# Row tiles outside and weight blocks inside in the second half of each expert's down projection

## The edit

In the second half of every expert's down projections the loop over row tiles becomes the outer one. TensorE first waits for all four blocks, then finishes one row tile after the other. The signal `dnb`, which told that a block was used up, is left to the first half; all four slots of the second half come free on `dn`, the last row tile's. The transposes of the next expert's gathered tile 4 and the list product take new places between the row tiles. A wait is added in a branch that these inputs don't enter.

```diff
         def wait_block(b):
             ve, i = divmod(b, 24)
             if i < 16:
                 p.wait_ge(S["up"], 64 * ve + 4 * i + 4)
-            elif (i - 16) % 4 < 3:
-                p.wait_ge(S["dnb"], 6 * ve + 3 * ((i - 16) // 4) + (i - 16) % 4 + 1)
+            elif i < 19:
+                p.wait_ge(S["dnb"], 3 * ve + i - 15)
             else:
-                p.wait_ge(S["dn"], 10 * ve + 5 * ((i - 16) // 4) + 5)
+                p.wait_ge(S["dn"], 10 * ve + (5 if i == 19 else 10))
...
+        def second_half(ve, r0, r1):
+            for q8 in range(4, 8):
+                t.wait_ge(*w_done(24 * ve + 16 + q8))
+            for r in range(r0, r1):
+                ps = down_bank(1, r)
+                if r:
+                    t.wait_ge(S["eva"], 8 * ve + r)
+                for f in range(NF):
+                    w = wblk(24 * ve + 20 + f // 8)[:, 512 * (f % 8):512 * (f % 8) + 512]
+                    if r < 4:
+                        q = mm(ps[:, :], ht3[:, f, 128 * r:128 * r + 128], w, f == 0, f == 31)
+                    else:
+                        q = mm(ps[64 * (f % 2):64 * (f % 2) + 64, :], ht3[:, f, 512:576], w, f < 2, f >= 30)
+                q.then_inc(S["dn"], 1)
...
-            for q8 in range(8):
+            for q8 in range(4):
                 down_block(e, q8)
-                if q8 < 5 and e + 1 < E:
+                if e + 1 < E:
                     transposes(e + 1, q8)
-                if q8 == 6 and e + 2 < E:
-                    lists(e + 3, 11)
+            second_half(e, 0, 1)
+            if e + 1 < E:
+                transposes(e + 1, 4)
+            second_half(e, 1, 4)
+            if e + 2 < E:
+                lists(e + 3, 11)
+            second_half(e, 4, 5)
```

More of the change, by code:

```diff
@@ L264, in sync_prog @@
         with s.If(more > 0):
+            s.wait_ge(S["gn"], 5 * NVE)
             s.dma_start(out=GX[:, 4096:4096 + NFAR], in_=d_fm).then_inc(S["fm_ld"], 16)
@@ L1351, in tensor_prog @@
                     up_unit(ve, u, regs[E])
-                for q8 in range(8):
+                for q8 in range(4):
                     down_block(ve, q8)
+                second_half(ve, 0, 5)
             for c in range(NFAR):
```

## The computation

```python
xn = _layernorm(x)                       # x: 1 x 16384 x 1024
x = x + long_convolution(xn) + moe(xn)   # the convolution is done as a scan over 128-row tiles
# moe, 8 experts, top 2, F = 4096:
for e in range(E):
    w_tok = mult1 * (idx[:, 0] == e) + mult2 * (idx[:, 1] == e)
    h = silu(x @ w1[e].T) * (x @ w3[e].T)
    out = out + w_tok[:, None] * (h @ w2[e].T)
```

## Baseline

| | |
|---|---|
| time, median (lowest to highest) | 1804.21 us (1798.3 to 1859.82) |
| profiled execution: time, span of its slowest core | 1795.8 us, 1794.0 us |
| spans of the eight cores | 1774.1 to 1794.0 us |
| busy: PE, PEld, DVE, ACT, POOL | 87%, 60%, 41%, 22%, 16% |
| DMA queue 0 (weight blocks, gathers, scatters) | 247.48 MB, 82.3% of 16 engines' span |
| DMA queue 1 | 40.41 MB, 7.9% |
| weight blocks loaded | 192 |
| granted TensorE clock, mean by core | 0.93 to 0.943 |

### One profiled run, no edit

How to read it: one execution, slowest core, us unless ns; L and a number is a source line. 1 busy time by engine, 2 the same in 40 slices (tenths; PEclk the granted TensorE clock), 3 DMA queues, 4 the chain that set the end, 5 groups by cost and what they waited for, 6 DMA issues and landing times.

```text
span 1794.0 us, 28086 instructions; the slowest of 8 cores (1774.1 to 1794.0 us)
## 1 busy us (share of the span) xinstructions
PE 1555.7 (87%) x11665; PEld 1085.0 (60%) x11674; DVE 738.7 (41%) x1663; ACT 388.2 (22%) x727; POOL 286.6 (16%) x337
## 2 busy tenths in 40 slices
PE   2535568999999969997999599996999999999994
PEld 0323457568855856475754578465874778468842
DVE  6531337238823645155722477234751522012200
ACT  0020112312331212122231122311231222212200
POOL 0000000141003200230002301041102300130003
PEclk7657789999999989998999899998999999999997
DMA  7099996999999998899999989899987999899854
GB/s 223 20 197 201 185 201 131 194 155 210 191 179 163 195 178 162 143 170 178 165 155 146 181 151 172 151 153 188 167 151 135 169 181 172 132 163 163 144 90 55
DMA packets 54184, 289.77 MB, mean 162 GB/s; under 512 B 6945, under 2 KB 6945, under 8 KB 28706
## 3 DMA queue, kind: packets, MB, share of 16 engines
q0 software_dynamic: 45696, 247.48, 82.3%
q1 hardware_dynamic: 8354, 40.41, 7.9%
HBM read 461.94 MB, written 35.65 MB: 277 GB/s over the span
## 4 chain that ended last, share of the span: by engine, by line
PE 73%; DMA 11%; issue 7%; DVE 4%; POOL 2%; DVEq 2%; ACT 0%; PEldq 0%; ACTq 0%; PEld 0%; POOLq 0%
PE PSF L1125 72%; DMA XROW<-x_shift 6%; DMA RING<-w_blocks 2%; POOL out L322 1%; DMA GX<-x_shift,IDX 1%; PE PSF L1206 1%; DMA out<-XH 1%; DMA out<-STG,IDX 1%; POOL GX L304 0%; DVE HT L880 0%; DVEq L809 0%; DVEq L561 0%; DVE BST L559 0%; DVE LAM L524 0%; PEldq L1176 0%
## 5 line engine op out<-in xcount | busy, mean ns | idle before, releaser
L1125 PE MATMUL PSF<-XETA,RING 128*128 128x256 bf16 (+1 forms) x4096 | 475.6, 280 | 62.4 <-DVE HT L880 57.9
L1125 PE MATMUL PSF<-RING,HT 128*128 128x512 bf16 (+1 forms) x2560 | 514.7, 380 | 0.0
L1125 PEld LDWEIGHTS PSF<-XETA,RING 128*128 128x128 bf16 x4096 | 407.4, 101 | 135.4 <-DVE HT L880 36.8
L1125 PE MATMUL PSF<-XETB,RING 128*128 128x256 bf16 (+1 forms) x4096 | 462.5, 275 | 1.0 <-issue 0.5
L1125 PEld LDWEIGHTS PSF<-XETB,RING 128*128 128x128 bf16 x4096 | 399.3, 98 | 70.2 <-issue 10.2
L880 DVE TENSOR_TENSOR HT<-SIL,PSF 128x256 bf16<-128x256 bf16 (+1 forms) x512 | 230.3, 454 | 414.8 <-ACT SIL L428 398.7
L1125 PEld LDWEIGHTS PSF<-RING,HT 128*128 128x128 bf16 (+1 forms) x2560 | 220.4, 100 | 273.6 <-issue 33.3
L428 ACT ACTIVATE SIL<-PSF 128x256 bf16<-128x256 f32 (+1 forms) x512 | 208.5, 411 | 768.7 <-PE PSF L1125 767.9
L286 POOL DMA_DIRECT2D RING<-w_blocks x192 | 112.7, 591 | 1358.0 <-PE PSF L1125 1315.4
L543 DVE COPY FOLD<-PSF 64x512 f32<-64x512 f32 x16 | 11.1, 693 | 350.4 <-PE PSF L1125 342.6
L322 POOL DMA_INDIRECT out<-STG,IDX x80 | 127.4, 1593 | 64.4 <-issue 40.3
(11 more groups left out here) (249 smaller groups left out, 757.8 us busy)
## 6 DMA issues: line engine op xcount, KB each, us to landing
RING<-w_blocks POOLq DMA_DIRECT2D x192, 1024.0 KB, 13.8
XROW<-x_shift SPq DMA_DIRECT2D x42, 512.0 KB, 13.4
out<-x_shift SPq DMA_DIRECT2D x16, 512.0 KB, 18.3
out<-XH POOLq DMA_DIRECT2D x16, 512.0 KB, 12.4
HT<-x_ownT SPq DMA_DIRECT2D x2, 2048.0 KB, 13.2
GX<-x_ownT SPq DMA_DIRECT2D x1, 2048.0 KB, 20.5
RING<-x_ownT SPq DMA_DIRECT2D x1, 2048.0 KB, 27.6
out<-STG,IDX POOLq DMA_INDIRECT x80, 11.0
```

Source lines behind the costliest of these rows:

```text
L1125: return t.matmul(o, l, r, start=first, stop=last, skip_group_check=True)
```

## A guess before measuring

TensorE was taken to set the time, with the DMA engines almost as full. From 1804 us, 19 us times 7 boundaries (133 us) plus 14 us of tail gave 1950 us; predicted 1945 us, range 1885 to 2000 us.

## Measured

New time over old: 1.0908, so slower.

| | before | after |
|---|---|---|
| median of the measured executions | 1832.01 us | 1959.73 us |
| ratio, 95% interval | | 1.0908 [1.0878, 1.0937] |
| span of the profiled execution | 1794.0 us | 1958.6 us |

The kernel became 9.1% slower.

What follows compares the result with a forecast made beforehand.

Steps and rivals of the forecast that it cites:

- The DMA engines lie idle for about 17 us per expert: Second half of each expert's down projections: only two freed slots can be filled, 15 us of loading in some 32 us.
- The late scatter holds up the next expert's first banks, some 20 us of TensorE idle at seven boundaries: After an expert's last product, evictions wait for the first half's scatter: up unit 0 some 15 us, unit 2 24 us later.
- The pause gives the DMA engines the time to regain what the ring lost, so both together cost only 19 us per boundary: At seven expert boundaries: TensorE's idle time lets weight loading catch up, so the costs don't add fully; 133 us in all.
- the ring's loss: Weight slots in the second half: all four come free only at its end, leaving DMA engines idle about 17 us per expert.
- 14 us more in the tail: End of the kernel, after the last expert: both scatters now follow each other, adding 14 us.
- Nothing saves time: At the boundary between experts: there was no wait to remove, so the change gains 0 us.
- The other side: not slower if the pause only replaced the wait at the eighteenth unit: Boundary idling replaces that 18.98 us wait, DMA keeps pace, scatter lands early: about 1815 us; chance 0.04 for within 2%.

Runs made afterwards that it cites:

- its control: The kernel before with the first-half scatter issued behind block 19 instead of 20: ratio 0.9974; with block loads halved too, 1726.19 us.

## Afterwards

### Why the prediction was right, and where its sum was off

The prediction was 1945 us, with a range of 1885 to 2000 us and 0.94 for slower; measured were 1959.73 us and 9.1% more than before. The main cause of the loss is double: two things that used to be let go in the course of the second half of an expert's down projections, up to 24 us before its end, are now let go at its end. One is the four weight slots: with these alone freed together the kernel took 5.2% longer (1884.01 us, ratio 1.0522). The other is the issue of the first half's scatter, which stands behind the wait for such a slot: with it alone moved late the kernel took 1891.53 and 1901.69 us, about 6% more. With both it is 9.1%. The new order of the loops had by itself no part in it that the times can show: the changed kernel with the scatter put back early took 1.0571 [1.0514, 1.0628] of the time before, and the old loops with the slots freed together and the same early scatter 1.0522 [1.0466, 1.0579]. The trace of the changed kernel has one wait of TensorE that belongs to that order, 5.72 us for having all four blocks before a second half begins.

Point by point:

- *The DMA engines lie idle for about 17 us per expert.* Right in kind, too small: the windows show a share of 0.05, 0.00 and 0.14 over 30 us at one boundary between experts, so about 28 us, and 25 to 28 us at four others. The prediction counted two loads within the second half, which starts at 1023.23 us; the first of them had been issued at 1014.70 us already, so that only one remained.
- *The late scatter holds up the next expert's first banks, some 20 us of TensorE idle at seven boundaries.* The mechanism was right: after the last product come a load issue, the scatter, its landing and the eviction, and the trace shows seven waits of TensorE for ScalarE's eviction where there were none. The term was mis-sized: 90.4 us for these and 4.3 us for VectorE's tile, together 94.7 us, so 13.5 us each. At the boundary looked at, the third unit started 21.8 us after the last product where 24 were counted, and two units and a scan step of the convolution lay between. The 2.2 us are mostly the scatter issues: the prediction took 2.4 us for each from the totals of a whole run (64.4 us idle in front of 80 of them), but 39 of those 64.4 us were two single waits, of 24.0 and 15.1 us; one behind the other they go out every 1.9 us.
- *The pause gives the DMA engines the time to regain what the ring lost, so both together cost only 19 us per boundary.* This is the step that failed, though two errors offset each other in the sum. The 19 us are less than the 21 us that it gave to the pause alone (20 us idle and 1 us at a lower clock), so the ring's loss was counted as nothing, inside a pause that was taken too long. Measured were 22.1 us per boundary: 164.6 us of growth less 10.1 us in the tail, over seven. The overlap is only partial: 5.2% and about 6% alone would make some 11% together, and 9.1% were measured, so around 2% of the span, some 40 us, is shared. That the number came out so near is luck in part. The sharing itself is real: without the pause TensorE's waits for block loads are 26.9 us, with it 8.4 us.
- *Where the ring's loss would show.* The prediction named no place. With the slots alone freed together the span grew by 89.3 us (1794.0 to 1883.3), but TensorE's waits for block loads only by 22.5 us (2.6 to 25.1); those put down to "issue" grew by 38.4 us and those for VectorE's products by 21.1 us. So most of it comes by a detour: loads issued in a burst on DMA engines that are full elsewhere (shares around 1.0) stand ahead of the next scatter; GpSimd waits for that scatter before it issues the scan's add to the output (68.6 us in all, against 9.4 before); ScalarE waits for the add to free its buffer; and TensorE's wait at the scan step behind an expert's eighteenth unit grows, at one expert from 18.98 to 28.08 us. When every block load was cut to half its bytes, the same common release cost 0.6% instead of 5.5% against its control, with the hole in the loading still there.
- *14 us more in the tail.* Measured 10.1 us: from the last product to the end of the span 22.5 us before (1771.5 to 1794.0) and 32.6 us after (1926.0 to 1958.6).
- *Nothing saves time.* Right. TensorE had no wait at the boundary or in the second half before that a new order could remove. The waits for VectorE's products (57.9 us before) stayed, 65.4 us after; one of them alone grew from 3.41 to 12.02 us.
- *The other side: not slower if the pause only replaced the wait at the eighteenth unit.* It did not: that wait depends on adds and scatters that come after the boundary, and it grew (26.61 us at one expert) beside the pause instead of shrinking.

The added parts nearly make up the growth of the span of 164.6 us: 94.7 us for evictions, 32.8 us more "issue" (97.5 less 64.7), 7.5 us more behind VectorE's products, 5.8 us more for block loads, 9.5 us more busy time of TensorE, a part of it at the lower clock behind a wait (behind the one of 26.61 us a 512-column product took 0.63 us, where it took 0.38 us at full clock; from 1120 us on, within that wait, the granted clock was 0.50), and 10.1 us of tail: 160.4 us.

What stays open: the overlap was worked out from ratios and has no interval, since for the kernel with only the late scatter there are but two times to compare. A version of the changed loops that frees each slot within the last row tile wasn't tried.

### What to carry to other kernels

Before a loop order is changed, list what each of its signals releases, also behind other engines' fixed order: here one wait for a weight slot stood in front of a scatter, and that scatter in front of a buffer and seven boundaries, some 105 us for one line's place. Where the loads nearly fill the DMA engines (queue 0 was busy 82.3% of the span here), count a hole in the refilling of a ring as lost time, even if every block still arrives before it is needed: here the hole came back as a backlog, and small transfers issued behind it paid. Look for such a loss not only at the waits for the loads but at the waits for scatters and adds, and test it with fewer bytes.

### What the runs showed of the hardware

What half-size loads did was unexpected, they hid the hole almost wholly: with queue 0 at 52.0% of the span, 20 us almost without loading at a boundary and a burst of four loads behind them cost 12 us in the whole kernel (1738.08 against 1726.19 us), where at full size, with 76.4%, the spans of the two kernels were 1883.3 and 1781.5 us. A block load had a median of 18.7 us from issue to landing when the slots were freed together at full size, 14.3 us when they were freed one by one, and 6.9 us against 5.9 us at half size. The rows of the pages at full size (KB each, median us from issue to landing), slots together:

```profile
RING<-w_blocks POOLq DMA_DIRECT2D x192, 1024.0 KB, 18.7
```

One by one:

```profile
RING<-w_blocks POOLq DMA_DIRECT2D x192, 1024.0 KB, 14.3
```
